# Attention output: transpose at the odd step's end, normalised form and projection half a step later

**Profile.** One profiled execution on the slowest core, in us unless ns is written; L12 is line 12 of the kernel. 1 busy time (PEld: TensorE's weight loads), 2 busy tenths in 40 slices (PEclk: granted clock), 3 DMA queues, 4 the chain that ended last, 5 costly groups with the idle time before them and its releaser, 6 DMA issues.

```text
span 478.0 us, 10727 instructions
## 1 busy us (share of the span) xinstructions
PE 419.7 (88%) x4010; PEld 339.4 (71%) x4010; DVE 277.5 (58%) x787; ACT 274.9 (58%) x523; POOL 131.7 (28%) x216
## 2 busy tenths in 40 slices
PE   3866898988889999989999999988899988888786
PEld 1436676666767799779778977986686767667675
DVE  7855574888762365296317641677665567615532
ACT  4671787886866721750493349117778758664351
POOL 3241241442120350080065006232434321200000
PEclk9895798999999999999999999997999999999999
DMA  7656536355433000000100243014455652101102
GB/s 215 192 147 191 175 113 163 126 146 175 132 87 91 2 1 23 3 0 1 26 1 10 66 127 122 1 44 106 128 142 173 157 175 76 40 2 50 38 20 68
DMA packets 51356, 42.51 MB, mean 89 GB/s; under 512 B 33543, under 2 KB 43710, under 8 KB 51300
## 3 DMA queue, kind: packets, MB, share of 16 engines
q1 hardware_dynamic: 51304, 41.82, 30.9%
HBM read 33.20 MB, written 8.29 MB: 87 GB/s over the span
## 4 chain that ended last, share of the span: by engine, by line
PE 49%; DVE 14%; ACT 10%; SPq 8%; issue 8%; DMA 7%; POOL 2%; DVEq 0%; ACTq 0%; POOLq 0%
PE bank L1595 14%; SPq L657 3%; PE bank L1613 3%; DMA hid<-qk_scratch 2%; ACT h L846 2%; PE s_pair L1434 2%; PE bank L1475 2%; PE st_pair L1456 2%; PE st_pair L1379 2%; PE s_pair L1379 2%; PE s_pair L1380 2%; PE s_pair L1383 2%; PE s_pair L1386 2%; SPq L652 2%; PE bank L1372 2%
## 5 line engine op out<-in xcount | busy, mean ns | idle before, releaser
L1180 DVE TENSOR_REDUCE mx<-s_pair 128x8 f32<-128x1024 f32 x64 | 78.1, 1220 | 38.3 <-PE s_pair L1434 37.7
L1595 PE MATMUL bank<-w_sb,hid 128*128 128x144 f32 x640 | 80.5, 286 | 0.9 <-DVE aT L1259 0.9
L1595 PEld LDWEIGHTS bank<-w_sb,hid 128*128 128x128 f32 x640 | 79.7, 190 | 1.9 <-DVE aT L1259 1.2
L907 ACT ACTIVATE pr<-st_pair 128x1024 f32<-128x1024 f32 x64 | 65.7, 1027 | 14.1 <-PE st_pair L1456 13.8
L956 ACT ACTIVATE hid<-s_pair 128x512 f32<-128x512 f32 x40 | 23.3, 612 | 51.4 <-PE s_pair L1386 51.4
L1434 PE MATMUL s_pair<-KA,QA 81*128 81x128 bf16 x416 | 35.4, 233 | 12.3 <-DMA KA<-qk_scratch 7.8
L1434 PEld LDWEIGHTS s_pair<-KA,QA 81*128 81x128 bf16 x416 | 27.5, 104 | 20.5 <-issue 11.9
L1475 PE MATMUL bank<-pr,V 128*10 128x128 f32 x1024 | 41.3, 280 | 0.0
L740 POOL TENSOR_TENSOR rstd<-var_eps,minus_half 128x4 f32<-128x4 f32 x16 | 16.5, 1028 | 85.6 <-DVE var_eps L1135 85.6
L1456 PE MATMUL st_pair<-QA,KA 83*128 83x128 bf16 x416 | 33.7, 227 | 2.1 <-DMA QA<-mT 2.1
L779 POOL TENSOR_TENSOR xs<-xs,tmp 128x144 f32<-128x144 f32 x32 | 17.1, 533 | 67.0 <-DVE tmp L1201 41.4
(11 more groups left out here) (268 smaller groups left out, 940.4 us busy)
## 6 DMA issues: line engine op xcount, KB each, us to landing
QA<-qk_scratch SPq DMA_DIRECT2D x26, 324.0 KB
KA<-qk_scratch SPq DMA_DIRECT2D x78, 108.0 KB
qk_scratch<-parts SPq DMA_DIRECT2D x16, 288.0 KB, 3.8
g_att<-gate_scratch SPq DMA_DIRECT2D x16, 144.0 KB, 4.4
g_mlp<-gate_scratch SPq DMA_DIRECT2D x8, 288.0 KB, 3.7
hid<-qk_scratch SPq DMA_DIRECT2D x6, 324.0 KB
hid<-qk_scratch SPq DMA_DIRECT2D x18, 108.0 KB
qk_scratch<-parts SPq DMA_DIRECT2D x16, 96.0 KB, 3.4
```

What stands on the lines that cost most here:

```text
L907: sc.activation(pr[:, Pn % 2, :], st_pair[:, :], ACT.Exp, scale=SCALE).then_inc(s["exp_s"], 1)
L1180: v.tensor_reduce(mx[:, HP * h:HP * (h + 1)], s_pair[:, :].rearrange("p (h k) -> p h k", k=SEQ), AX.X, ALU.max).then_inc(s["max_s"], 1)
L1595: last = te.matmul(dst, hid[:, at:at + SEQ], w2_sb[:, MT1 * e + i, :], start=(i == 0), stop=(i == MT1 - 1))
```

**Old kernel.**

- median of 2 runs: 477.19 us (476.22 to 478.17)
- profiled execution, time: 479.81 us
- profiled execution, span: 478.0 us
- mean granted clock of TensorE: 0.964 of full speed
- PE, matmuls: 419.7 us busy, 88%
- PEld, weight loads: 339.4 us busy, 71%
- DVE: 277.5 us busy, 58%
- ACT: 274.9 us busy, 58%
- POOL: 131.7 us busy, 28%

**Task.**

```python
h = modulate(layer_norm(x), shift, scale)
q, k, v = heads(h @ w_qkv)
att = softmax(einsum('bhqd,bhkd->bhqk', q, k) * 9 ** -0.5)
o = einsum('bhqk,bhkd->bhqd', att, v)     # (16, 128, 144) after merging the heads
x = x + gate[:, None, :] * (o @ wo + wo_b)
# layer 0: gate logits, top 2 of 4 experts, gelu(xn @ w1[e]) @ w2[e], weighted
# layer 1: gelu(xn @ fc1) @ fc2
x = x + gate_mlp[:, None, :] * mlp(modulate(layer_norm(x), ...))
```

**Patch.** In an odd step OUT_T moves behind `first` and `late`, directly ahead of PV; ATT_T leaves the odd step. It comes in the next even step, after `mid` and ahead of `first` and `late`, and PROJ comes behind them in the same even step. The end of the attention follows suit.

```diff
             yield from mid
             if h == 0 and 0 <= b - 2:
+                yield "ATT_T", B0 + b - 2
+            yield from first
+            yield from late
+            if h == 0 and 0 <= b - 2:
                 yield "PROJ", B0 + b - 2
             if h == 1 and 0 <= b - 1:
                 yield "OUT_T", B0 + b - 1
-            yield from first
-            yield from late
             if 0 <= p - 1:
                 yield "PV", P0 + p - 1
-            if h == 1 and 0 <= b - 1:
-                yield "ATT_T", B0 + b - 1
 
         def attention_end(L):
...
             yield "PV", NP * (L + 1) - 1
-            yield "PROJ", B1 - 2
+            yield "ATT_T", B1 - 2
             yield "UP_PE", (L, 0, 2)
             yield "OUT_T", B1 - 1
+            yield "PROJ", B1 - 2
             yield "GELU", (L, 0, 0)
```

**Estimate beforehand.** The prediction took TensorE, walking its events in order, as the attention's limit. It summed -18 us (vanished `an` wait) + 17 + 11 (new waits at PROJ) = +10 us, giving 487 us, range 477 to 495.

**Effect.** Change in run time: +2.9%.

| | before | after |
|---|---|---|
| median | 478.74 us (10 runs, 475.2 to 484.3) | 494.03 us (11 runs, 489.46 to 499.21) |
| ratio | | 1.0292, 95% interval 1.0246 to 1.0339 |
| profiled execution: time, span | 479.81 us, 478.0 us | 489.46 us, 487.7 us |
| PE busy, PEld busy | 419.7 us, 339.4 us | 419.7 us, 337.9 us |
| mean granted clock in the profile | 0.964 | 0.969 |

The change makes the kernel 2.9% slower. The ratio is of fast runs alone (in the slow ones the granted clock is lower), so it is a little lower than that of the medians. The profiled execution of after is the fastest of its kernel, so the two spans show 9.7 us of the loss. TensorE does the same work, and its matmuls are busy for the same time; in these two profiles the loss is idle time.

A forecast was written before the change was run, and what follows sets the result against it.

The forecast's parts named there:

- The wait for the normalised output vanishes: At ATT_T, TensorE's idling for VectorE's `an`, up to 18.3 us over 32 batches, was to vanish: at most -18 us.
- A copy behind the exponentials makes PROJ wait: In even steps PROJ waits for ScalarE's `aT` copy: about 1.4 us without preparation work, 0.5 us or more with it.
- The two terms of this wait: At PROJ: 12 x 1.4 = 17 us without TensorE preparation work, 0.7 x 16 = 11 us with it.
- the forecast's 0.5 to 1.2 us: Wait remaining at PROJ in each of the 16 even steps whose preparation work hides part; 0.7 us taken for the sum.
- The gain of 18 us: At ATT_T, the vanished wait for `an`, weight loads and matmuls counted together, entered the sum as -18 us.
- the cost of 28 us: The new wait at PROJ for `aT`, entered in the sum as +17 us and +11 us.
- Waits for loads may swallow some of the loss: Waits for loads might absorb some of the +10 us; no size was given.
- the forecast of +10 us, 487 us: Whole kernel: -18 + 17 + 11 = +10 us, 487 us, slightly over 2% slower; slower by over 2% had 0.48.
- The strongest way to the other side: Scores' waits absorb most of PROJ's standstill, `an` gain counts fully: about 470 us; within 2% had 0.42, faster 0.10.
- the two terms that it had: The new wait at PROJ, 17 + 11 us, and the vanished wait for `an` at ATT_T, -18 us.

**Why the prediction was right.**

The main cause of the slower time is PROJ's wait for `aT`. With the transpose of the normalised output in the even step, ScalarE meets the copy to `aT` behind the exponentials of that step, and TensorE stands in front of the projection. In the profile the weight loads idle 28.1 us there, against 1.5 us before. With ScalarE's copy alone put ahead of the exponentials that wait is 9.2 us, and the ratio to before falls from 1.029 to 1.016 (1.0084 to 1.0236), so about half of the loss is shown to come from ScalarE's order. With the transpose put ahead of the transposed scores, which leaves 2.0 us of the wait, the ratio is 1.0134 (1.0049 to 1.0219); with the first transpose (of the copied values, OUT_T) back ahead of the preparation as well, it is 1.0055 (1.001 to 1.01). How the rest is shared between the late first transpose and a lower granted clock stays open.

- **The wait for the normalised output vanishes.** It did: 18.3 us of idle time, loads and matmuls added up, became 1.4.
- **A copy behind the exponentials makes PROJ wait, 1.4 us where the step has no preparation and about 0.5 us behind the value products.** The timeline shows 1.39 and 0.64 us. The exponentials are the long part of this path, 1.02 us for 1024 columns. The Trainium skill, ScalarE: Activation LUTs, section What ACT_TABLE_LOAD costs, gives an activation with immediate scale and bias as 186 ns + 0.833 ns per column; an estimate from it is 1039 ns, and the trace agrees with a mean of 1025 ns.
- **The two terms of this wait, 17 us for the 12 even steps without preparation work on TensorE and 11 us for the other 16, make 28 us.** The weight loads waited 28.1 us in total, by the timeline 16.6 us in the 12 and 11.5 us in the 16. Among the 16 the single waits were spread more widely than the forecast's 0.5 to 1.2 us: four had none, the longest was 1.43 us. That their sum came out is partly luck.
- **The gain of 18 us, from the vanished wait, was mis-sized.** It added the idle time of weight loads (12.6 us) and matmuls (5.7 us), which lie over each other, while the cost of 28 us was reckoned for the loads alone. On the loads the gain was 11.2 us. And even that wasn't time to be had: with nothing changed in the steps of the kernel before but this transpose moved ahead of the next even step's scores there is hardly a wait left at it (0.9 us), and the kernel takes 480.26 us against 478.82 us, ratio 1.0043 (0.9998 to 1.0088). Other waits grew and the matmuls were busy longer (427.0 us against 419.7).
- **Three terms were left out of the sum.** The first transpose, now behind the preparation, waited 7.1 us less for the copied values, and the value products 3.8 us less for the exponentials; waits for GpSimd (the split maxima and the low halves of the normalised input) added 10 us. Those for the split maxima go with the place of the second transpose: 0.2 us with it at the odd step's end, before and when it was put back there, and 3.0 to 4.1 us in every kernel with it in the even step. With the projection alone put directly behind that transpose the others are gone, but the kernel is slower (516.7 us). By which path these waits arise isn't shown.
- **Waits for loads may swallow some of the loss.** They did: the matmuls' own waits for the loaded keys fell from 7.8 to 2.9 us.

These are the two rows for that last point, of the kernel before and of the kernel after (PE's waits: us in total, times, longest):

```profile
PE s_pair L1434 <- DMA KA<-qk_scratch: 7.8, 5, 4.3
```

```profile
PE s_pair L1435 <- DMA KA<-qk_scratch: 2.9, 2, 2.5
```

So the forecast of +10 us, 487 us, had its direction and its cause right, and was somewhat low: the ratio of 1.0292 on 478.74 us is 14 us. That it is as near as that, and that the two spans differ by 9.7 us, is partly luck: on the loads the two terms that it had make 26.6 - 11.2 = +15.4 us, and what it left out took back nearly 6 us. The strongest way to the other side, about 470 us, had the recovered wait count in full and the scores' waits absorb most of the new one; neither came.

**What to carry to other kernels.**

An event that passes through several strictly ordered engines is only as early as its latest place on any of them: when TensorE's transpose moves, look at what stands ahead of the copy on ScalarE, not only at the gap that the move closes. Here about half of the loss lay in one instruction of ScalarE being behind another (1.029 to 1.016 with the two exchanged). And count a closed gap as a gain only up to the next wait behind it; closing 12.6 us of idle loads without opening a new large one bought nothing that could be measured.

**What the runs showed of the hardware.**

TensorE's granted clock can hold through repeated short standstills. A stretch of the kernel after in which the weight loads stood still once for 0.64 and twice for 1.39 us stays at 1.00, the 2.4 GHz level (columns: stretch, length, busy us and count of PE, PEld, DVE, ACT, POOL, granted clock, DMA share, GB/s):

```profile
384.00:398.00 14.00, 11.15 (x170) 8.75 (x168) 8.56 (x15) 8.15 (x14) 2.47 (x7) 1.00 0.65 170
```

With the kernel after changed only in that ATT_T stands ahead of the transposed scores, one wait near the end of the attention, 1.36 us for the split maxima, was followed by 0.63 us for the normalised output, and there the clock fell to 0.50, the 1.2 GHz level:

```profile
412.00:413.60 1.60, 0.60 (x16) 0.31 (x16) 1.60 (x5) 0.05 (x1) 0.89 (x3) 1.00 0.00 0
413.60:414.40 0.80, 0.23 (x1) 0.10 (x1) 0.73 (x5) 0.26 (x1) 0.02 (x1) 0.72 0.23 88
414.40:418.40 4.00, 4.00 (x35) 3.13 (x36) 2.12 (x12) 1.74 (x3) 1.54 (x2) 0.50 0.32 99
```

Eight weight loads of the transposed scores took 1.00 us in that stretch, where they take 0.49 us at the full clock (410.32 us in the same run). Runs of one kernel with a lower mean clock tend to be longer: with nothing changed in the steps of the kernel before but ATT_T put ahead of the even step's scores, 475.04 us at 0.971 and 481.23 us at 0.952.
